# The hidden layer's product z as three fp32r products of split operands, with its ReLU on VectorE

### What does this kernel compute?

```python
def hypergraph_conv(x, adj, W, b):
    H = (adj != 0).astype(x.dtype)
    w = adj.reshape(N, -1)[:, :C]
    xw = jnp.einsum('ncd,hd->nch', x, W)
    Dn = jnp.einsum('nce,ne->nc', H, w)            # then 1 / Dn where Dn > 0
    Be = H.sum(axis=1)                             # then 1 / Be where Be > 0
    m = Be[:, :, None] * jnp.einsum('nce,nch->neh', H, xw)
    return Dn[:, :, None] * jnp.einsum('nce,neh->nch', H, m) + b

h = relu(hypergraph_conv(x, adj, W1, b1))          # 256 -> 512
h = layer_norm(h, gamma, beta)                     # over the 512
y = hypergraph_conv(h, adj, W2, b2) + x            # 512 -> 256
out = _layernorm(x + y)                            # over the 256
```

### What does the change do?

W1 and v are each split into a high part (scaled a little below the value, rounded to fp32r), a low part and a mixed part, such that z is `high·high + low·low`, scaled by `GROWN`, plus `mix·mix`. Each tile of z takes six fp32r matmuls in place of two fp32 ones: four into a bank (`z_main`), then ScalarE multiplies that bank in place by `GROWN` and adds the bias, then two more into the same bank (`z_mix`, two tiles behind). ReLU moves from ScalarE to VectorE. The 8 tiles of z take 8 banks in place of 4, and the banks of u, q, p and s are renumbered. v's low and mixed parts lie in the memory of HT16, so the DMA transposes of the next graph wait for the end of z, and its row sums and residual go behind z on VectorE. W1's three parts are made once, in the first graph.

```diff
-Z_BANK = (4, 5, 6, 7)
+Z_BANK = (4, 5, 6, 7, 0, 1, 2, 3)
+LAG = 2
+SPLIT = 4096.0
+SHRINK = 1.0 - 1.0 / 8192.0
+GROWN = 1.0 + 1.0 / SPLIT
-P_BEFORE_S = (3, 4, 4, 4, 7, 8, 8, 8)
+P_BEFORE_S = (3, 4, 4, 4, 5, 6, 7, 8)
...
                     for k in range(SLOTS, K):
                         sp.wait_ge(h16_set, (n + 1) * K + k - SLOTS + 1)
                         load_adj(n + 1, k)
-                        transpose_h(k - SLOTS)
-                    for i in range(PAIRS):
-
-                        sp.wait_ge(h16_set, (n + 1) * K + SLOTS + i + 1)
+
+                    sp.wait_ge(z_done, (n + 1) * T)
+                    load_weights_row(n + 1)
+                    for k in range(SLOTS):
+                        transpose_h(k)
+                    sp.wait_ge(resid_set, (n + 1) * K)
+                    load_x(n + 1, 0)
+                    sp.wait_ge(h16_set, (n + 2) * K)
+                    load_x(n + 1, 1)
+                    for k in range(SLOTS, K):
+                        transpose_h(k)
+                    for i in range(2, PAIRS):
                         load_x(n + 1, i)
-                        transpose_h(SLOTS + i)
...
+                for g in range(G):
+                    h, b = g // DB, g % DB
+                    act.wait_ge(v_set, n * G + g + 1)
+                    nc.scalar.activation(v_high[:, b, h * BANK:(h + 1) * BANK], v_bank[:, g, :], ACT.Copy,
+                                         scale=SHRINK).then_inc(v_high_set, 1)
...
-                for t in range(T):
+                def scale_z(t):
+                    act.wait_ge(z_main_done, n * T + t + 1)
+                    nc.scalar.activation(banks[Z_BANK[t]][:, :], banks[Z_BANK[t]][:, :], ACT.Identity,
+                                         scale=GROWN, bias=b1col[:, t % HB:t % HB + 1]).then_inc(z_scaled, 1)
...
+                for t in range(LAG + 1):
+                    scale_z(t)
+                for t in range(T):
+                    if t + LAG + 1 < T:
+                        scale_z(t + LAG + 1)
+                    square_hidden(t)
+                    if t == HB:
                         split_sum(0)
...
+                for g in range(G):
+                    h, b = g // DB, g % DB
+                    pool.wait_ge(v_high_set, n * G + g + 1)
+                    nc.gpsimd.tensor_tensor(v_low[:, b, h * BANK:(h + 1) * BANK], v_bank[:, g, :],
+                                            v_high[:, b, h * BANK:(h + 1) * BANK].bitcast(F32),
+                                            ALU.subtract).then_inc(v_low_set, 1)
...
+                def mix_v(g):
                     h, b = g // DB, g % DB
+                    dve.wait_ge(v_high_set, n * G + g + 1)
+                    nc.vector.scalar_tensor_tensor(v_mix[:, b, h * BANK:(h + 1) * BANK],
+                                                   v_high[:, b, h * BANK:(h + 1) * BANK].bitcast(F32), GROWN,
+                                                   v_bank[:, g, :], ALU.mult, ALU.subtract).then_inc(v_mix_set, 1)
+
+                def relu_z(t):
+                    dve.wait_ge(z_done, n * T + t + 1)
+                    nc.vector.tensor_scalar(hidT[:, t % HB, t // HB * BANK:(t // HB + 1) * BANK],
+                                            banks[Z_BANK[t]][:, :], 0.0, None, ALU.max).then_inc(relu_set, 1)
...
                     store_v(1)
+                    mix_v(0)
                     for i in range(PAIRS):
                         output_tiles((2 * i, 2 * i + 1), n)
+                    mix_v(1)
...
                     set_h16(n + 1, 3)
+                mix_v(2)
                 if not first:
                     store_v(3)
...
+                relu_z(0)
+                mix_v(3)
+                relu_z(1)
                 if not last:
-                    row_sum(n + 1, 0)
+                    set_h16(n + 1, 4)
+                relu_z(2)
...
                     if i == 1:
                         node_sums(1)
+                    if i < 2:
+                        residual(i)
                     if not last and i < 2:
                         set_h16(n + 1, 6 + i)
+                    elif not last:
+                        row_sum(n + 1, i - 2)
                     store_q(2 * i)
                     store_q(2 * i + 1)
                 dve.wait_ge(q_lo, n * K + K)
                 if not last:
-                    row_sum(n + 1, 4)
-                    row_sum(n + 1, 5)
+                    for k in range(2, 5):
+                        row_sum(n + 1, k)
...
+                def z_main(t):
...
+                    for b in range(DB):
+                        nc.tensor.matmul(banks[Z_BANK[t]][:, :], w1_high[:, b, rows], v_high[:, b, nodes],
+                                         start=(b == 0), stop=False)
+                    if hb == 0:
+                        pe.wait_ge(v_low_set, n * G + (h + 1) * DB)
+                    for b in range(DB):
+                        mm = nc.tensor.matmul(banks[Z_BANK[t]][:, :], w1_low[:, b, rows], v_low[:, b, nodes],
+                                              start=False, stop=(b == DB - 1))
+                    mm.then_inc(z_main_done, 1)
+
+                def z_mix(t):
...
+                    pe.wait_ge(z_scaled, n * T + t + 1)
+                    for b in range(DB):
+                        mm = nc.tensor.matmul(banks[Z_BANK[t]][:, :], w1_mix[:, b, rows], v_mix[:, b, nodes],
+                                              start=False, stop=(b == DB - 1), skip_group_check=True)
+                    mm.then_inc(z_done, 1)
+
                 for t in range(T):
...
-                    for b in range(DB):
-                        mm = nc.tensor.matmul(banks[Z_BANK[hb]][:, :], w1[:, b, hb * P:(hb + 1) * P],
-                                              vT[:, b, h * BANK:(h + 1) * BANK], start=(b == 0), stop=(b == DB - 1))
-                    mm.then_inc(z_done, 1)
+                    z_main(t)
+                    if t >= LAG:
+                        z_mix(t - LAG)
+                for t in range(T - LAG, T):
+                    z_mix(t)
```

More of the change, by code:

```diff
@@ L16 @@
 HT_VECTOR = (2, 4, 6, 7)
-U_BANK = (2, 3, 0, 1, 4, 5, 6, 7)
-Z_BANK = (4, 5, 6, 7)
+U_BANK = (0, 1, 2, 3, 4, 5, 6, 7)
+Z_BANK = (4, 5, 6, 7, 0, 1, 2, 3)
 SUM_BANK = (4, 5)
-Q_BANK = (0, 1, 2, 3, 6, 7, 0, 1)
-P_BANK = (4, 5, 2, 3, 6, 7, 0, 1)
-S_BANK = (2, 3, 4, 5, 0, 1, 6, 7)
+Q_BANK = (6, 7, 0, 1, 2, 3, 6, 7)
+P_BANK = (4, 5, 0, 1, 2, 3, 6, 7)
+S_BANK = (0, 1, 4, 5, 2, 3, 6, 7)
+LAG = 2
+SPLIT = 4096.0
+SHRINK = 1.0 - 1.0 / 8192.0
+GROWN = 1.0 + 1.0 / SPLIT
 TURN_BANK = (7, 6)
@@ L71, in graph_kernel @@
         feat = sb("feat", [P, K, 2 * D], F32R)
-        vT = nc.alloc_sbuf_tensor_at("vT", [P, DB, C], F32, offset=feat_bytes)
+        v_high = nc.alloc_sbuf_tensor_at("v_high", [P, DB, C], F32R, offset=feat_bytes)
+        v_bank = nc.alloc_sbuf_tensor_at("v_bank", [P, G, BANK], F32, offset=feat_bytes + 8192)
         square = nc.alloc_sbuf_tensor_at("square", [P, 2, BANK], F32, offset=feat_bytes + 8192)
@@ L79, in graph_kernel @@
         H16 = sb("H16", [P, K, C], BF16)
+        ht16_bytes = nc.sbuf_base
         HT16 = sb("HT16", [P, K, C], BF16)
-        w1 = sb("w1", [P, DB, DH])
+        v_low = nc.alloc_sbuf_tensor_at("v_low", [P, DB, C], F32R, offset=ht16_bytes)
+        v_mix = nc.alloc_sbuf_tensor_at("v_mix", [P, DB, C], F32R, offset=ht16_bytes + 8192)
+        w1 = nc.alloc_sbuf_tensor_at("w1", [P, DB, DH], F32, offset=ht16_bytes)
+        w1_rest = nc.alloc_sbuf_tensor_at("w1_rest", [P, 2, DB, DH], F32, offset=ht16_bytes + 4096)
+        w1_high = sb("w1_high", [P, DB, DH], F32R)
+        w1_low = sb("w1_low", [P, DB, DH], F32R)
+        w1_mix = sb("w1_mix", [P, DB, DH], F32R)
         w2 = sb("w2", [P, HB, D + 1])
@@ L88, in graph_kernel @@
         diagonal = sb("diagonal", [P, KH, P])
-        beta_cols = sb("beta_cols", [P, HB, P])
-        gamma_cols = sb("gamma_cols", [P, HB, P])
         b2_row = sb("b2_row", [P, D])
@@ L101, in graph_kernel @@
         whole = sb("whole", [P, 2, D])
+        parts_bytes = nc.sbuf_base
         parts = sb("parts", [P, 2, BANK], F32R)
+        beta_cols = nc.alloc_sbuf_tensor_at("beta_cols", [P, HB, P], F32, offset=parts_bytes)
+        gamma_cols = nc.alloc_sbuf_tensor_at("gamma_cols", [P, HB, P], F32, offset=parts_bytes + 2048)
         gcol = sb("gcol", [P, HB])
@@ L152, in graph_kernel @@
         p_scaled, p_whole, p_hi, p_lo = sem("p_scaled"), sem("p_whole"), sem("p_hi"), sem("p_lo")
-        v_set = sem("v_set")
+        v_set, v_high_set, v_low_set, v_mix_set = sem("v_set"), sem("v_high_set"), sem("v_low_set"), sem("v_mix_set")
+        w1_high_set, w1_rest_set, w1_set = sem("w1_high_set"), sem("w1_rest_set"), sem("w1_set")
+        z_main_done, z_scaled = sem("z_main_done"), sem("z_scaled")
         relu_set, square_set, sqsum_set = sem("relu_set"), sem("square_set"), sem("sqsum_set")
@@ L226, in graph @@
                 spread_dinv(n, first)
-                if not last:
```

(114 more changed lines are left out.)

### Where does the old version spend its time?

How to read it: one execution, slowest core, us unless ns; L and a number is a source line. 1 busy time by engine, 2 the same in 40 slices (tenths; PEclk the granted TensorE clock), 3 DMA queues, 4 the chain that set the end, 5 groups by cost and what they waited for, 6 DMA issues and landing times.

```text
span 722.3 us, 10358 instructions
## 1 busy us (share of the span) xinstructions
PE 711.2 (98%) x3073; PEld 548.8 (76%) x3073; DVE 512.1 (71%) x1253; ACT 338.9 (47%) x671; POOL 262.0 (36%) x325
## 2 busy tenths in 40 slices
PE   8999999999999999999999999999999999999996
PEld 7766888678885788858888588876888668886785
DVE  4849677796677876777867767678677796674625
ACT  6515365244734357252661627515366244743434
POOL 0312653036430463305442055411553035430444
PEclk9999999999999999999999999999999999999999
DMA  8519502764019520296005860076502751011001
GB/s 307 196 63 233 171 0 60 183 139 146 1 58 232 123 109 0 83 236 165 39 0 138 192 193 0 1 180 167 174 0 54 191 133 29 1 29 59 1 1 58
DMA packets 88708, 74.88 MB, mean 104 GB/s; under 512 B 69224, under 2 KB 70128, under 8 KB 88688
## 3 DMA queue, kind: packets, MB, share of 16 engines
q1 hardware_dynamic: 88688, 74.64, 38.2%
HBM read 51.52 MB, written 8.42 MB: 83 GB/s over the span
## 4 chain that ended last, share of the span: by engine, by line
PE 94%; DMA 2%; DVE 1%; issue 1%; POOL 1%; ACT 0%; POOLq 0%; SPq 0%; DVEq 0%
PE bank L881 16%; PE bank L798 16%; PE bank L872 15%; PE bank L852 15%; PE bank L898 14%; PE bank L791 14%; PE bank L772 2%; PE bank L860 1%; DMA adj_sb<-in_adj 1%; DMA dinv_row<-degrees 1%; PE bank L781 1%; PE bank L752 0%; POOL add_lo L437 0%; DVE resid L709 0%; DVE stats L495 0%
## 5 line engine op out<-in xcount | busy, mean ns | idle before, releaser
L881 PE MATMUL bank<-feat,H 128*128 128x512 f32 x512 | 119.0, 392 | 0.0
L798 PE MATMUL bank<-HT,mid 128*128 128x512 f32 x512 | 118.1, 390 | 0.5 <-issue 0.5
L872 PE MATMUL bank<-w,hidT 128*128 128x257 f32 x512 | 113.9, 379 | 0.0
L898 PE MATMUL bank<-mid,HT 128*128 128x512 f32 x496 | 113.7, 389 | 0.0
L798 PEld LDWEIGHTS bank<-HT,mid 128*128 128x128 f32 x512 | 95.9, 188 | 21.3 <-issue 1.3
L852 PE MATMUL bank<-vT,w 128*128 128x512 f32 x256 | 111.3, 592 | 0.4 <-DVE vT L568 0.4
L881 PEld LDWEIGHTS bank<-feat,H 128*128 128x128 f32 x512 | 96.1, 188 | 19.9
L872 PEld LDWEIGHTS bank<-w,hidT 128*128 128x128 f32 x512 | 96.8, 189 | 14.9
L898 PEld LDWEIGHTS bank<-mid,HT 128*128 128x128 f32 x496 | 93.1, 188 | 19.3
L324 ACT ACTIVATE hidT<-bank,b1col 128x512 f32<-128x512 f32 x64 | 43.8, 684 | 126.8 <-PE bank L852 126.8
L791 PE MATMUL bank<-feat,H 128*128 128x512 f32 x448 | 102.7, 389 | 0.0
(11 more groups left out here) (84 smaller groups left out, 810.9 us busy)
## 6 DMA issues: line engine op xcount, KB each, us to landing
adj_sb<-in_adj SPq DMA_DIRECT2D x64, 512.0 KB, 5.3
x_sb<-in_x SPq DMA_DIRECT2D x32, 256.0 KB, 3.4
out<-resid SPq DMA_DIRECT2D x31, 256.0 KB, 2.8
w_row<-in_adj SPq DMA_DIRECT2D x8, 512.0 KB, 6.5
dinv_row<-degrees SPq DMA_DIRECT2D x8, 512.0 KB, 5.4
HT<-H SPq DMA_TRANSPOSE x56, 4.8
w<-in_w2t SPq DMA_DIRECT2D x1, 512.0 KB, 6.3
w<-in_w1t SPq DMA_DIRECT2D x1, 512.0 KB, 6.5
```

Of the source, the lines that this page charges most:

```text
L798: mm = nc.tensor.matmul(banks[g][:, :], mid[:, k, part * D + b * P:part * D + (b + 1) * P], HT[:, k, h * BANK:(h + 1) * BANK], start=(k == ...
L872: mm = nc.tensor.matmul(banks[Q_BANK[j]][:, 0:D + 1], hidT[:, b, j * P:(j + 1) * P], w2[:, b, :], start=(b == 0), stop=(b == HB - 1))
L881: mm = nc.tensor.matmul(banks[P_BANK[j]][:, :], H[:, k, j * P:(j + 1) * P], feat[:, k, :], start=(k == 0), stop=(k == K - 1))
L898: mm = nc.tensor.matmul(banks[S_BANK[j]][:, :], HT[:, k, j * P:(j + 1) * P], mid[:, k, :], start=(k == 0), stop=(k == K - 1))
```

### How long did it take before?

| | before |
|---|---|
| median of 3 runs, us | 723.79 (722.62 to 723.87) |
| the profiled execution, us | 724.11 |
| its span in the profile, us | 722.3 |
| TensorE matmul busy, us (share) | 711.2 (98%) |
| VectorE, ScalarE, GpSimd busy, us | 512.1, 338.9, 262.0 |
| granted TensorE clock | 0.998 |
| chain that ended last, TensorE's share | 94% |
| DMA, MB moved and share of 16 engines | 74.64, 38.2% |

### What did the forecast say?

TensorE was taken as the bound, its matmuls busy 98% of the span: 723.8 - 22.7 (z) + 5.6 (hand-overs in seven graphs) + 2.4 (first graph) = 709 us, with 699 to 720 holding it 8 times in 10.

### What happened to the run time?

The edit cost 4.6% of the run time.

| | before | after |
|---|---|---|
| median, us (4 runs each) | 723.83 (722.62 to 724.02) | 756.94 (755.7 to 759.36) |
| ratio after / before | | 1.0465 (95% interval 1.0436 to 1.0495) |
| the profiled execution, us; its span | 724.11; 722.3 | 759.36; 757.4 |
| TensorE matmul busy, us (share) | 711.2 (98%) | 711.9 (94%) |
| VectorE, GpSimd busy, us | 512.1, 262.0 | 584.6, 330.5 |

A forecast was written before the change was run, and what follows sets the result against it.

The forecast's parts named there:

- The price of z on TensorE: z's matmuls: six fp32r matmuls a tile cost 1.38 us, not 1.74; z falls from 111.3 to 88.6 us, 22.7 us off.
- the sum of what is given back: Waits at z's start (about half a microsecond) and q's end (0.3 us): 0.8 us in each of seven graphs, 5.6 us.
- The first graph's own 2.4 us: First graph: four v tiles at once, each with a 1.27 us GpSimd subtraction, plus W1's split, cost 2.4 us.
- Transposes and row sums find room in q and p: Next graph's transposes and row sums, moved out of z, fit into q and p; no cost was entered.
- p's chain starts earlier because the row sums have left z: q's end: both residual additions join the chain to p, but it starts earlier without row sums in z; 0.3 us allowed.
- The late last tile of v: z's start: three mixed parts of about 0.6 us each make v's last tile over 1 us later, its copy preceding the scalings.
- The way to the other side: VectorE held up by GpSimd's subtractions in v, late chain to p: 3.5 us a graph, about 729 us; slower had chance 0.12.
- the hoped-for z: z stage in each graph: 2.8 us shorter through the six fp32r matmuls a tile.

### Why was the prediction wrong?

The prediction said 709 us, from 22.7 us won on TensorE and 8 us given back. Measured were 756.94 us, 33.1 more than before.

- **The price of z on TensorE was right.** Six fp32r matmuls a tile were priced at 1.38 us. In the undisturbed part of z a tile takes 1.36 us. In the last graph, where VectorE has no next graph to prepare, z falls from 13.8 to 11.4 us.
- **The step that failed is the sum of what is given back: 0.5 us at z's start and 0.3 us at q's end in each graph.** Measured in a middle graph: at z's start 2.06 us of waiting and some 1.6 us of matmuls at the lower clock, so that z grew by 1.08 us instead of falling by 2.8, which is 3.9 us given back in place of 0.5; at q's end p's stage grew by 3.85 us in place of 0.3, of which 2.63 are idle TensorE, in four breaks.
- **The first graph's own 2.4 us was too low as well, but mattered less.** The prediction set it for the four tiles of v that come at once and for W1's split. In the trace z of that graph waits 0.36, 1.70, 0.90 and 0.37 us, 3.3 us in all.
- **What was missing from that sum is that VectorE and GpSimd hold each other up**, and this is the main cause of the measured outcome: the largest of the causes that the runs part from each other. The sum added durations as each engine had them alone. Beside a row sum, GpSimd's pair of low parts of q took 2.47 us, not 1.42; with the row sums moved two places later, out of the chain, the pair took 1.43 and the kernel 736.35 us, 20.6 less. Of these, 14.6 us are p's stage, 2.1 us shorter in each of seven graphs; the rest goes with the low clock in z, which came in one middle graph in place of six. Beside GpSimd's new subtractions, VectorE's eight output tiles took 4.62 us, not 2.68; with those subtractions held back they took 2.67.
- **The trace of before had the price.** It shows the eight output tiles alone at 2.68 us. In p it already had row sums (L470) beside GpSimd's subtractions, and there one subtraction took 1.35 us, nearly as long as two without a row sum (1.45):

```profile
304.00 2.68 DVE L508 TENSOR_SCALAR resid<-resid,mv,rstd 128x256 f32<-128x256 f32 x8 [0.27 <-POOL rstd L404]
...
349.67 1.45 POOL L428 TENSOR_TENSOR mid<-whole,mid 128x256 fp32r<-128x256 f32 x2 [0.34 <-ACT mid L355]
...
350.85 1.36 DVE L470 CUSTOM_DVE_ANT_0 junk<-H,w_row 128x1024 f32<-128x1024 bf16 x1
...
351.46 1.35 POOL L428 TENSOR_TENSOR mid<-whole,mid 128x256 fp32r<-128x256 f32 x1 [0.34 <-ACT mid L355]
```

- **"Transposes and row sums find room in q and p" was half right.** The transposes did: with the row sums gone and the transposes left in the same stretch, GpSimd's pairs took 1.43 us, as before. The row sums did fill time in which VectorE waited for GpSimd, but they slowed the very subtractions that it waited for.
- **"p's chain starts earlier because the row sums have left z" was wrong.** ReLU, the mixed parts and the adding of the squares fill VectorE in z, and the node sums start 4.5 us after z's end (161.21 - 156.74), where it was 3.9. Read from the start of one pair of low parts to the next, the two residuals add 1.6 us to the chain and the row sums 2.1; the last low part comes 24.4 us after z's end, not 20.2.
- **The late last tile of v was seen, but not its size or its queue.** I had it over 1 us later; it came 2.9 us into z. The ScalarE copy of that tile stands ahead of all scalings; with three scalings put ahead of it, that alone, z took 12.35 us and the kernel 742.85, 14.1 less. This is the second cause that a run shows by itself. How much of the tile's lateness is GpSimd's doing stays open: with GpSimd's subtractions of v held back until the output tiles were done, those took 2.67 us again, but the subtractions then met other work of VectorE, TensorE's waits in z grew from 2.06 to 2.48 us, and the kernel took 751.9.
- **The way to the other side that the prediction named was near to what happened**: VectorE held up by GpSimd's new subtractions in v, with a late chain to p, given 0.12 for any slower time. It did not have GpSimd held up by VectorE in q, and at 3.5 us a graph it was priced too low: the loss against the hoped-for z was 2.8 + 5.1 = 7.9 us in a middle graph.

With the scalings put first and the row sums and residuals moved out of the chain, the kernel took 731.14 us, and with no row sum or residual left in or beside the chain to p 728.9 us, against 723.2 before. That is 28.0 of the 33.1 us. The rest is bound up with VectorE's fuller program: in that last run p's wait was gone, but the two row sums moved to s's end made v 1.75 us longer in the graph read, and z still waited 1.08 us for the last low part of v. Whether an order exists in which all of it fits was not tried.

### What carries over to other kernels?

Where VectorE and GpSimd work side by side, an operation put "into the shadow" of a wait must be priced together with the engine that is being waited for: look in the trace of before for a stretch where the two already overlap, and take the duration from there, not from where each runs alone. Before work is moved off a saturated engine, find what stands just behind each hand-over in every engine's queue; a copy of 0.6 us that waits for a late producer holds up all that follows it in program order. A stage that is cheaper on TensorE is worth only as much as the elementwise chain around it can follow.

### What did the runs show of the hardware?

- After a wait of 2.06 us in z, TensorE's granted clock was 0.54 in the stretch from 146.7 to 150.1 us (0.57 to 0.66 in the like stretches of the five middle graphs that followed): matmul pairs started 0.85 us apart instead of 0.455, nearly twice as long, so that most of the stretch was at the lower of the two levels, 1.2 GHz. It cost some 1.6 us each time: z took 14.93 us with it, and 13.33 with the same wait and no fall, in the run with the row sums moved. It is not a matter of that wait alone: in that run the same 2.06 us was followed by a fall in one middle graph out of six, and with the residuals moved as well in none. What decides it is not shown.
- A break in TensorE's stream cost more than its idle time in p: four breaks with 2.63 us of idle time made p 3.85 us longer, and three with 0.9 us, in the run with the row sums moved, 1.76 us longer, which is 0.3 us more for each.
- ScalarE multiplying a PSUM bank in place between two accumulating groups of matmuls took 0.66 us or less for a bank, and with two tiles of lag TensorE did not wait for it once the first three scalings stood ahead of the last tile's copy.
